# A four-layer transformer block: last feed-forward in products of parts, graph layer with block keys and token-first values

### What does this kernel compute?

```python
for d in range(2):
    A = (adj if d == 0 else swapaxes(adj, 1, 2))[:, :, :20, :]
    kv = self_feat[:, :20]
    qh = (self_feat @ Wq[d].T + bq[d]).reshape(B, N, H, 16)
    kh = (kv @ Wk[d].T + bk[d]).reshape(B, 20, H, 16)
    aff = einsum('bnhd,bmhd->bnhm', qh, kh) / sqrt(16)
    aff = where(A.sum(-1)[:, :, None] > 0, aff, NEG) + (A @ w_bias + b_bias)[:, :, None]
    w = softmax(aff)
    out_t = einsum('bnhm,bmf->bnhf', w, kv)
    output += einsum('bnhf,hgf->bnhg', out_t, Wout[d]) + bout[d]
x = v + relu(output)
...
h = rmsnorm(x, g2) * (1 + scale2) + shift2
a, gate = split(h @ w_fc + b_fc)          # 256 -> 2 x 1024
x = x + (a * silu(gate)) @ w_fo + b_fo    # 1024 -> 256
```

### What was edited?

- In every norm the inverse deviation reaches all partitions by four transposes of a broadcast column; the diagonal matrix on VectorE and the product with ones go.
- Graph layer: ScalarE writes the keys straight into masked blocks with a scale and a bias for each head of a half; scores are products of 64-row halves. Values are produced with tokens on the partitions, in blocks of two heads with both directions, padded to 32 tokens. GpSimd's mask products and TensorE's value transposes go. The loops over groups are unrolled in the last two layers.
- Last layer: the weights are split in the first group, the norm output once a group, the hidden values in each of 8 steps (rounding on ScalarE, rest on GpSimd); the products are split products. Some buffers are shared to make room, the order of the table changes, and a small product ahead of each block of scores goes. The weight `w_fc` is loaded at the start of the layer and no longer during the one before.

```diff
-    def vector_diagonal(self, v, n, w):
-
-        v.wait_ge(self.inverted.sem, self.inverted.after(n))
-        shape = [P, self.CHUNKS, P]
-        self.nc.vector.tensor_tensor(self.sum[:].rearrange("p (c t) -> p c t", t=P), self.K["ident"].unsqueeze(1).broadcast_to(shape),
-                                     self.inv[:].unsqueeze(2).broadcast_to(shape), ALU.mult).then_inc(self.diagonal.sem, 1)
-
     def tensor_spread(self, pe, n, w):
 
-        pe.wait_ge(self.diagonal.sem, self.diagonal.after(n))
-        self.nc.tensor.matmul(self.ps, self.K["ones"][:], self.sum[:], start=True, stop=True).then_inc(self.spread.sem, 1)
+        pe.wait_ge(self.inverted.sem, self.inverted.after(n))
+        for c in range(self.CHUNKS):
+            column = self.inv[:, c:c + 1].broadcast_to([P, P])
+            last = self.nc.tensor.transpose(self.ps[:, c * P:(c + 1) * P], column, self.K["ident"])
+        last.then_inc(self.spread.sem, 1)
...
+                    elif kind == "k":
                         for t in range(KT):
                             dst = ps[:, t * GB * NGT:(t + 1) * GB * NGT]
                             for k in range(KT):
-                                last = nc.tensor.matmul(dst, w_at("l2_w" + kind, d, k)[:, t * P:(t + 1) * P], first_tokens(sfk[:, k]), start=(k == 0), stop=(k == KT - 1))
+                                last = nc.tensor.matmul(dst, w_at("l2_wk", d, k)[:, t * P:(t + 1) * P], first_tokens(sfk[:, k]), start=(k == 0), stop=(k == KT - 1))
+                    else:
+
+                        for b in range(NP):
+                            at = (d * NP + b) * S
+                            for k in range(KT):
+                                for r in range(P // PAD):
+                                    last = nc.tensor.matmul(ps[r * PAD:(r + 1) * PAD, b * P:(b + 1) * P], sfk[:, k, at:at + PAD],
+                                                            K["l2_wv"][:, k, r * P:(r + 1) * P], start=(k == 0), stop=(k == KT - 1))
                     last.then_inc(g_fm.sem, 1)
...
             def scores(n, u, p):
-                pe.wait_ge(g_kb.sem, g_kb.after(n, p))
                 pe.wait_ge(g_fe.sem, g_fe.after(n, 5))
                 g_a0.wait(pe, n, p - 1)
                 for d in range(DIRS):
+                    for t in range(KT):
+                        for r in range(2):
+                            rows = slice(r * ROWS, (r + 1) * ROWS)
+                            for b in range(2):
+                                tok = (2 * p + b) * S
+                                dst = ps_s[b * S:(b + 1) * S, r].rearrange("p (h d m) -> p h d m", d=DIRS, m=PAD)[:, t * HR:(t + 1) * HR, d, 0:NGT]
+                                last = nc.tensor.matmul(dst, q[rows, u, d * KT + t, tok:tok + S], key_blocks[rows, u, d * KT + t, 2 * p + b],
+                                                        start=True, stop=True)
+                last.then_inc(g_s.sem, 1)
+
+            def probs_t(n, p):
+
+                pe.wait_ge(g_pn.sem, g_pn.after(n, p))
+                for half in range(2):
+                    g_pt.wait(pe, n, 2 * (p - 1) + half)
+                    for i in range(HP // 2):
+                        at = (half * HP // 2 + i) * 2
+                        last = nc.tensor.transpose(ps_r[:, half, i * P:(i + 1) * P], sc[:, p % 2, at:at + 2].rearrange("p h d m -> p (h d m)"), K["ident"])
+                    last.then_inc(g_t.sem, 1)
+
+            def attend(n, p, u):
+                pe.wait_ge(g_fe.sem, g_fe.after(n, 6 + p // 2))
+                pe.wait_ge(g_pt.sem, g_pt.after(n, 2 * p + 1))
+                g_or.wait(pe, n, p - 2)
+                for t in range(KT):
                     for b in range(2):
-                        for t in range(KT):
-                            tok = (2 * p + b) * S
-                            last = nc.tensor.matmul(ps_s[b * S:(b + 1) * S, d, t * KC:(t + 1) * KC], q[:, u, d * KT + t, tok:tok + S],
-                                                    key_blocks[:, p % 2, b, d * KT + t], start=True, stop=True)
-                last.then_inc(g_s.sem, 1)
-
-            def probs_t(n, p):
-
-                pe.wait_ge(g_pn.sem, g_pn.after(n, p))
-                for d in range(DIRS):
-                    g_vb.wait(pe, n, 4 * (p - 1) + 1 + d)
-                    for i in range(NC):
-                        last = nc.tensor.transpose(ps_r[0:R, d, i * P:(i + 1) * P], sc[:, p % 2, d, i * R:(i + 1) * R], K["ident"])
-                    last.then_inc(g_t.sem, 1)
-
-            def values_t(n, p, i):
-
-                b, d = i // 2, i % 2
-                if i == 0:
-                    pe.wait_ge(g_vc.sem, g_vc.after(n, p))
-                    g_vb.wait(pe, n, 4 * (p - 1) + 3)
-                elif i == 3:
-                    pe.wait_ge(g_vb.sem, g_vb.after(n, 4 * p))
-                else:
-                    g_pt.wait(pe, n, 2 * p + i - 1)
-                for c in range(NC):
-                    a = value_cols[:, b, d * KT + c // 2, (c % 2) * R:(c % 2 + 1) * R]
-                    last = nc.tensor.transpose(ps_r[0:R, (i + 2) % 3, c * P:(c + 1) * P], a, K["ident"])
-                last.then_inc(g_v.sem, 1)
-
-            def attend(n, p):
-                pe.wait_ge(g_vb.sem, g_vb.after(n, 4 * p + 3))
-                pe.wait_ge(g_pt.sem, g_pt.after(n, 2 * p + 1))
-                g_or.wait(pe, n, p - 1)
-                for b in range(2):
-                    for c in range(NC):
-                        for d in range(DIRS):
-                            half = (c % 2) * CH * DH
-                            last = nc.tensor.matmul(ps_o[half:half + CH * DH, 0, c // 2 * P + b * S:c // 2 * P + (b + 1) * S], value_blocks[0:R, 2 * b + d, c],
-                                                    pt[0:R, d, c, b * S:(b + 1) * S], start=(d == 0), stop=(d == DIRS - 1))
+                        for c in range(HP // KT):
+                            chunk = (c // 2) * 2 * KT + t * 2 + c % 2
+                            last = nc.tensor.matmul(ps_o[c * 2 * DH:(c + 1) * 2 * DH, p % 2, t * P + b * S:t * P + (b + 1) * S],
+                                                    value_blocks[:, u, 2 * p + b, t * HP // KT + c], pt[:, chunk, b * S:(b + 1) * S], start=True, stop=True)
                 last.then_inc(g_o.sem, 1)
...
                     elif kind == "k":
                         if d == 0:
-                            g_kb.wait(act, n, -NP - 1)
+                            g_s.wait(act, n, -NP - 1)
                         for t in range(KT):
                             j = d * KT + t
-                            last = nc.scalar.activation(kt[:, w, j], ps[:, t * GB * NGT:(t + 1) * GB * NGT], ACT.Identity,
-                                                        bias=kb[:, j:j + 1], scale=1.0 / np.sqrt(DH))
+                            src = ps[:, t * GB * NGT:(t + 1) * GB * NGT].rearrange("p (b m) -> p b m", m=NGT)
+                            for h in range(HR):
+                                last = nc.scalar.activation(key_blocks[:, w, j, :, h], src, ACT.Identity, bias=kbm[:, j, h:h + 1], scale=ks[:, h:h + 1])
                     else:
                         if d == 0:
-                            g_vc.wait(act, n, -NP - 1)
-                        last = nc.scalar.copy(vt[:, w, d * KT:(d + 1) * KT].rearrange("p a n -> p (a n)"), ps[:, 0:KT * GB * NGT])
+                            g_o.wait(act, n, -NP - 1)
+                        for e in range(2):
+                            rows = slice(e * ROWS, (e + 1) * ROWS)
+                            src = ps[rows].rearrange("p (b h n) -> p b h n", b=NP, n=DH)
+                            last = nc.scalar.copy(value_blocks[rows, w, d * NP:(d + 1) * NP, :, e * DH:(e + 1) * DH], src)
...
-            def blocks(n, p, u):
-
-                pool.wait_ge(g_fe.sem, g_fe.after(n, 1))
-                g_s.wait(pool, n, p - 2)
-                mask = K["head_mask"].unsqueeze(1).unsqueeze(3).broadcast_to([P, DIRS * KT, HT, NGT])
-                for b in range(2):
-                    at = (2 * p + b) * NGT
-                    a = kt[:, u, :, at:at + NGT].unsqueeze(2).broadcast_to([P, DIRS * KT, HT, NGT])
-                    last = nc.gpsimd.tensor_tensor(key_blocks[:, p % 2, b].rearrange("p j (h m) -> p j h m", m=NGT), a, mask, ALU.mult)
-                last.then_inc(g_kb.sem, 1)
-
-            def value_columns(n, p, u):
-                pool.wait_ge(g_fe.sem, g_fe.after(n, 7))
-                g_v.wait(pool, n, 4 * (p - 1) + 3)
-                mask = K["head_mask"].unsqueeze(1).unsqueeze(3).broadcast_to([P, DIRS * KT, HT, NGT])
-                for b in range(2):
-                    at = (2 * p + b) * NGT
-                    a = vt[:, u, :, at:at + NGT].unsqueeze(2).broadcast_to([P, DIRS * KT, HT, NGT])
-                    last = nc.gpsimd.tensor_tensor(value_cols[:, b].rearrange("p j (h m) -> p j h m", m=NGT), a, mask, ALU.mult)
-                last.then_inc(g_vc.sem, 1)
...
             def down(n, j):
```

(98 more changed lines are left out.)

205 lines of the change are left out of this document (108 added, 97 removed).

### What did one profiled run look like?

How to read it: one execution, slowest core, us unless ns; L and a number is a source line. 1 busy time by engine, 2 the same in 40 slices (tenths; PEclk the granted TensorE clock), 3 DMA queues, 4 the chain that set the end, 5 groups by cost and what they waited for, 6 DMA issues and landing times. The chain is left out here.

```text
span 3476.2 us, 47071 instructions
## 1 busy us (share of the span) xinstructions
PE 3164.0 (91%) x17528; PEld 2043.5 (59%) x17528; DVE 2152.4 (62%) x2522; ACT 1358.2 (39%) x1977; POOL 1556.8 (45%) x1067
## 2 busy tenths in 40 slices
PE   4899999968999999989999998699999999999998
PEld 3466666646777777666666666444454444444444
DVE  5677777634555555388888888455555555555552
ACT  1233333324444444344444444233334443333342
POOL 1455555424333333377877778333333332333330
PEclk7999999979999999999999999699999999999999
DMA  5000000010000000010000000000000000000000
GB/s 199 3 0 0 0 0 0 0 46 1 0 0 0 0 0 0 25 56 22 21 21 21 21 21 11 1 1 13 7 6 6 6 6 6 6 12 6 6 7 13
DMA packets 17177, 49.44 MB, mean 14 GB/s; under 512 B 1488, under 2 KB 8016, under 8 KB 16848
## 3 DMA queue, kind: packets, MB, share of 16 engines
q1 hardware_dynamic: 17104, 48.45, 3.9%
HBM read 40.05 MB, written 8.39 MB: 14 GB/s over the span
## 5 line engine op out<-in xcount | busy, mean ns | idle before, releaser
L554 POOL TENSOR_TENSOR l_h_low<-l_h,l_h_high 128x512 fp32r<-128x512 f32 x256 | 384.7, 1510 | 349.3 <-ACT l_h_high L549 349.3
L1674 PE MATMUL l_psag<-l_m,weights_a 128*128 128x512 f32 x1024 | 482.4, 605 | 27.0 <-DVE l_m L451 27.0
L1674 PEld LDWEIGHTS l_psag<-l_m,weights_a 128*128 128x128 f32 x1024 | 187.1, 191 | 259.8 <-issue 248.2
L547 ACT ACTIVATE l_h<-l_psh,bias_columns 128x512 f32<-128x512 f32 x256 | 175.8, 687 | 334.1 <-PE l_psh L471 333.2
L1661 PE MATMUL l_pso<-l_h,l_fo 128*128 128x512 f32 x512 | 243.6, 598 | 0.0
L471 PE MATMUL l_pso<-l_h_high,l_w_high 128*128 128x512 f32 x512 | 240.2, 469 | 0.0
L1714 ACT ACTIVATE l_silu<-l_psag,bias_columns 128x512 f32<-128x512 f32 x128 | 87.7, 685 | 373.0 <-PE l_psag L1674 373.0
L1741 POOL TENSOR_TENSOR l_scores<-l_scores,l_sums 128x1024 f32<-128x1024 f32 x64 | 121.7, 1902 | 245.8 <-DVE l_sums L1756 245.8
L471 PE MATMUL l_psh<-l_m_high,l_w_high 128*128 128x512 f32 x512 | 216.0, 422 | 14.9 <-issue 8.9
L1335 POOL TENSOR_TENSOR l_key_blocks<-l_k,constants 128x640 f32<-128x640 f32 x128 | 218.0, 1723 | 0.0
L1807 DVE SCALAR_TENSOR_TENSOR l_h<-l_psag,bias_columns,l_silu 128x512 f32<-128x512 f32 x128 | 96.0, 750 | 187.8 <-PE l_psag L1674 187.8
(11 more groups left out here) (307 smaller groups left out, 7125.1 us busy)
## 6 DMA issues: line engine op xcount, KB each, us to landing
l_adj<-in_adj SPq DMA_DIRECT2D x16, 880.0 KB, 4.5
x_all<-in_x SPq DMA_DIRECT2D x16, 512.0 KB, 3.6
out_x<-x_all SPq DMA_DIRECT2D x16, 512.0 KB, 2.6
weights_a<-in_L_cond_W SPq DMA_DIRECT2D x2, 1024.0 KB, 17.3
l_w<-in_L_cond_mlp_w SPq DMA_DIRECT2D x2, 1024.0 KB, 7.6
weights_a<-in_L_cond_w_fc SPq DMA_DIRECT2D x1, 2048.0 KB, 10.0
x_all<-in_L_cond_Wm SPq DMA_DIRECT2D x1, 1536.0 KB, 7.3
x_all<-in_L_cond_film_w SPq DMA_DIRECT2D x2, 512.0 KB, 9.2
```

The costliest lines, as they stand in the source:

```text
L547: self.nc.scalar.activation(self.h[:, b], self.ps_h[:, j % 2], self.func, bias=self.b1[:, j:j + 1]).then_inc(self.act.sem, 1)
L554: self.nc.gpsimd.tensor_tensor(self.h_low[:, b], self.h[:, b], self.h_high[:, b], ALU.subtract).then_inc(self.low.sem, 1)
L1674: last = nc.tensor.matmul(ps_ag[:, part], w_fc[:, k, c:c + P], min_[:, u, k], start=(k == 0), stop=(k == KT - 1))
```

### What were the times without the change?

| | us |
|---|---|
| median of 3 runs | 3477.52 (3474.01 to 3478.68) |
| profiled execution | 3478.36 |
| its span | 3476.2 |
| TensorE busy (PE) | 3164.0 (91%) |
| VectorE busy (DVE) | 2152.4 (62%) |
| ScalarE busy (ACT) | 1358.2 (39%) |
| GpSimd busy (POOL) | 1556.8 (45%) |
| graph layer: start of the row-sum product (line 1163) in its first group, in its last | 1471.8, 2103.6 |

### What happened to the run time?

Faster: a run takes 3.2% less time than it did.

The changed kernel takes 3363.97 us (median of 4 runs, 3359.46 to 3370.55) against 3476.49 us for the kernel before, measured beside it. The ratio is 0.9678, with a 95% interval of 0.966 to 0.9696: 112 us less, where 341 had been forecast. The profiled execution has a span of 3357.7 us.

The account below looks back on a forecast made before the run. TensorE, 91% busy, was taken to bound the kernel wherever the change acts. Products -169, small products -12, norms -58, graph layer -140 and +35 given back sum to -344: about 3135 us, range 3050 to 3230.

Parts of the forecast that it names:

- Cheaper products in the last layer: Last layer's feed-forward: three split products, 0.69 us, replace each f32 product of 0.91 us; 768 products, 169 us less.
- the small products that are gone: Last layer: the two-column products ahead of the scores go, some 12 us less, an estimate.
- One slot of lag hides most; I give back 35 us: Last layer: lag hides most of GpSimd's 128 rests of 1.51 us; 35 us added, with single buffers and weight splitting.
- Norms, 58 us less: All norms: four transposes replace the f32 spread product, 38 us; VectorE's diagonal leaves the chain, perhaps 20 us more.
- Graph layer, 140 us less with VectorE as the new limit: Graph layer: about 200 us less for TensorE, of which 140 us taken because VectorE becomes the limit.
- The floor of 33 us a group: Graph layer: VectorE, busy 418 of 540 us, hardly lets the 42 us a group fall under 33.
- The strongest way to a slower kernel, every rest exposed: Last layer: GpSimd's rest exposed every step, 193 us; graph layer keeps its length; ends near 3495 us; chance of slower 0.02.

### Why was the prediction wrong?

The main cause of the outcome: in the last layer three results that TensorE waits for were made late, because in the queues of GpSimd and ScalarE they stood behind another instruction. Twice that instruction was itself waiting, and once it was other work of 2 us. The whole gain of the cheaper products there became idle time and lost clock. The layer took 1280.5 us before and 1284.7 us after. With three entries of its order moved and every instruction kept, the kernel took 3247.0 us instead of 3364.0 us. These 117 us are about half of the 229 us that lie between the forecast of 3135 us and the time. With the order mended the last layer took 1174.3 us, 106 less than before, where 165 less had been forecast. So 59 us are still missing there, for which the size of the first term below is the main reason found; 48 us are missing in the graph layer and 9 us ahead of it.

1. **Cheaper products in the last layer, 0.91 to 0.69 us each, 169 us less: right in mechanism, too high in size, and not seen in the time.** TensorE was idle 31 of 1150 us before in the steady part of the layer and 135 after, though it had less to do. Its busy time a group was to fall by 12.5 us, with the norms' part and the small products that are gone. It fell from 72.6 to 66.3 us, and to 64.2 us with the order mended, 8.4 us less. No run separates the products from the other two terms. But one block of each form shows why the price was high: behind f32 matmuls of another step, the six starts of parts took 1.49 us (2719.74 to 2721.23 us) where four f32 ones had taken 1.82, which is 0.33 us for two products and not the 0.44 of the steady spacing. By that, 768 products give 127 us, an estimate.

2. **"One slot of lag hides most; I give back 35 us": this is the step that failed.** It priced what the rounding and rest of the hidden values, the single buffers and the splitting at the start would cost. The length of the new work (1.5 us of GpSimd, 128 times) was held against the lag, and not what stands ahead of each instruction in its queue. TensorE's wait for the rest itself was 42.9 us in the steady part, near the 35. What the sum had at nothing is the waits for the sum of squares, 49.7 us, and for the scores, 39.1 us, and the clock behind them. The rounding of the last hidden piece waits behind the rounding of the norm output, which waits for VectorE. The sum of squares waits behind a normalisation of scores, which waits for its sums. The first scores wait behind the making of keys. The places in the queues cost at least 117 us, since three moves brought that much: the sum of squares moved alone brought 72 us, and the rounding moved alone 34. A kernel that left the roundings and rests of the hidden values out altogether took 3259.2 us, no better than the one that kept them in better places. The splitting at the start did not show: from the first product of the layer to the first store it took 154.5 us, against 158.3 before.

3. **The clock was not in the sum.** The granted clock was 1.00 in the steady part of the last layer before and 0.95 after. In one group TensorE sat idle for 3.55 us, and for the next 7 us its matmuls started 0.43 us apart instead of 0.23, a clock of 0.52, which is the lower level, 1.2 of 2.4 GHz. With the order mended, TensorE's busy time for the same 6507 matmuls fell by 36 us and its idle time by 74 us, so a third of what the waits cost was clock. The Trainium skill, "TensorE: Matmul & The Clock Gate", Part 1, What's actually happening, says that the gate knows these two levels and that activity, or its lack, chooses between them. The trace agrees: idle time came first and the 0.52 stretch right behind it. Not each wait was followed by it: behind one of 2.64 us in the same group the clock stayed at 1.00.

4. **The order of the steps was taken as neutral.** The prediction spoke of single buffers and of splitting at the start, but priced nothing for the new order. The kernel with the new order and shared buffers and the feed-forward in plain f32 took 3361.3 us and 75.5 us a group, against 74.6 us a group before the change. TensorE waited 40.6 us there for the sum of squares, for which it had not waited before. The difference is about 1 us a group, net of the cheaper norms that this kernel has too.

5. **Norms, 58 us less: near, as far as it can be seen.** The part ahead of the graph layer, with two thirds of the norms, lost 30.3 us where 39 were forecast. The last third lies in the last layer, and no run separates it.

6. **Graph layer, 140 us less with VectorE as the new limit: right in kind, too high.** It lost 92.4 us, 42.1 to 37.0 us a group, with VectorE busy 89% of the time. The floor of 33 us a group came from a stretch that begins 72 us before the layer, with VectorE busy 77%. Inside the layer it was busy 465 of 550 us before, which is 35.6 us a group. That it came to 33.0 us after the change, so near to the floor, is luck. The forecast of 140 us also assumed that VectorE would hardly wait, and it stood idle for 52 of 470 us, 25 of them for exponentials of ScalarE. Without the maximum and its subtraction (two VectorE instructions in each of 64 slots) the layer took 32.9 us a group and the kernel, in one run, 69 us less. So VectorE's work did set the pace, by its amount or by its place in each slot's chain, which that run does not separate.

7. **The strongest way to a slower kernel, every rest exposed:** it did not come. TensorE waited for the rest 15 times in the steady part, about once a group and not in all 8 steps, 42.9 us in all.

### What carries over to other kernels?

When work is added to an engine that is half idle, its length is not the price. Go through the engine's queue in order and ask, for every result that the busiest engine needs, which instruction stands ahead of it and what that one waits for; here one entry moved by a few places was worth 72 us and another 34 us. An order that was harmless can become harmful when the steps around it move or get shorter: two of the three places stood so in the kernel before, without a wait. Read the idle time of the helper, not only its busy time: here GpSimd and ScalarE sat idle for 8 and 6 us in front of one instruction, and for the last 2 and 4 us of these another one stood ready behind it. And when the busiest engine is TensorE, a wait can cost more than its length: here 74 us of idle time came with 36 us of lost clock.

### What did the runs show of the hardware?

- GpSimd's long products stretch VectorE's. In the graph layer the subtraction of the maximum takes 0.83 us alone, and 3.27 us where it starts beside GpSimd's product of 4.20 us over the adjacency. The maximum itself, which reads one tensor, takes its usual 0.82 us beside the same product:

```profile
1708.21 0.83 DVE L1409 TENSOR_TENSOR l_scores<-l_scores,l_max 128x640 f32<-128x640 f32 x1
...
1717.23 0.82 DVE L1407 TENSOR_REDUCE l_max<-l_scores 128x32 f32<-128x640 f32 x1
1718.08 3.27 DVE L1409 TENSOR_TENSOR l_scores<-l_scores,l_max 128x640 f32<-128x640 f32 x1
```

```profile
1716.47 4.20 POOL L1319 TENSOR_TENSOR l_adj<-l_adj,constants 128x1760 f32<-128x1760 f32 x1
```

  GpSimd's ends at 2.59 us into VectorE's (1720.67), and 0.68 us are left, about the length of the subtraction alone. The Trainium skill, "SBUF — State Buffer", section SBUF: two separate sides, says that a VectorE instruction with two SBUF inputs and one of GpSimd that reads SBUF exclude each other for a whole instruction. These rows agree, the 0.82 us of the maximum, with one input, among them.

- Four transposes of a broadcast column start and end within about 0.4 us in the place of one f32 product of 512 columns: with the new kernel the spread row at 2765.09 is followed by the next matmul at 2765.50. That one is followed by the next part 0.31 us later and not 0.23, so a little of their time may show there.

```profile
2765.09 0.65 PE L434 MATMUL l_psy<-constants,l_inv 128*128 128x128 f32 x4
2765.50 0.48 PE L466 MATMUL l_pso<-l_h_high,l_fo_high 128*128 128x512 f32 x1
2765.81 0.40 PE L466 MATMUL l_pso<-l_h_high,l_fo_low 128*128 128x512 f32 x1
```
